# A mixture of experts of a decoder, its routed tokens sorted into blocks, the low halves of the weights made by GpSimd

**Profiler page.** The page is one execution under the profiler, slowest core; times in us unless marked ns, Lnnn a source line. Parts: engine busy times, 40 slices in busy tenths (PEclk is TensorE's granted clock), DMA queues, the critical chain, the costliest instruction groups (busy, mean ns, idle before and its releaser), DMA issues. The chain is left out here.

```text
span 2478.5 us, 34599 instructions
## 1 busy us (share of the span) xinstructions
PE 1936.0 (78%) x12585; PEld 1728.8 (70%) x12585; DVE 1535.8 (62%) x2153; ACT 1174.1 (47%) x2037; POOL 841.5 (34%) x387
## 2 busy tenths in 40 slices
PE   4656666556799759999999987996999619999990
PEld 2445465556799749888888976885889508888880
DVE  4989999898566663543534445665776514545445
ACT  4676768565455424434344433333444305555550
POOL 3988887975100050220211003442333260000005
PEclk8787878768899969999999998998999759999995
DMA  2100011000100020000000004001000042444413
GB/s 80 34 27 34 27 34 35 26 34 9 39 10 9 14 101 1 35 2 35 35 1 1 1 21 142 0 0 40 10 9 4 8 165 99 134 132 133 141 59 105
DMA packets 52275, 113.03 MB, mean 46 GB/s; under 512 B 9216, under 2 KB 35200, under 8 KB 46656
## 3 DMA queue, kind: packets, MB, share of 16 engines
q1 hardware_dynamic: 41024, 95.06, 11.4%
q0 software_dynamic: 3072, 8.39, 1.0%
q10 hardware_dynamic: 8064, 8.00, 0.9%
HBM read 89.28 MB, written 22.15 MB: 45 GB/s over the span
## 5 line engine op out<-in xcount | busy, mean ns | idle before, releaser
L87 PE MATMUL e_a<-e_w_lo,e_hid_hi 128*128 128x256 f32 x1248 | 352.8, 283 | 12.2 <-DVE e_hid_lo L1497 12.2
L1497 DVE TENSOR_TENSOR e_hid_lo<-e_hid,e_hid_hi 128x512 fp32r<-128x512 f32 x192 | 170.3, 892 | 309.2 <-ACT e_hid_hi L1427 308.9
L88 PE MATMUL e_a<-e_w_hi,e_hid_lo 128*128 128x256 f32 x1248 | 352.1, 282 | 0.0
L89 PE MATMUL e_a<-e_w_hi,e_hid_hi 128*128 128x256 f32 x1248 | 351.6, 282 | 0.0
L1420 ACT ACTIVATE e_hid<-e_u,e_b_now 128x512 f32<-128x512 f32 x192 | 132.6, 691 | 339.5 <-PE e_u L89 299.4
L382 PE MATMUL m_ps_t<-ident,m_h 128*128 128x128 f32 x512 | 102.3, 365 | 213.3 <-DVE m_h L684 183.2
L87 PE MATMUL e_u<-e_xnt_lo,e_w_hi 128*128 128x512 f32 x624 | 253.0, 405 | 18.0 <-ACT e_hid L1420 9.7
L87 PEld LDWEIGHTS e_a<-e_w_lo,e_hid_hi 128*128 128x128 f32 x1248 | 236.9, 190 | 29.0 <-DVE e_hid_lo L1497 14.7
L88 PE MATMUL e_u<-e_xnt_hi,e_w_lo 128*128 128x512 f32 x624 | 248.6, 398 | 0.0
L89 PE MATMUL e_u<-e_xnt_hi,e_w_hi 128*128 128x512 f32 x624 | 247.8, 397 | 0.0
L88 PEld LDWEIGHTS e_a<-e_w_hi,e_hid_lo 128*128 128x128 f32 x1248 | 236.8, 190 | 11.6
(11 more groups left out here) (344 smaller groups left out, 4927.8 us busy)
## 6 DMA issues: line engine op xcount, KB each, us to landing
e_raw<-in_e_W SPq DMA_DIRECT2D x42, 1024.0 KB, 5.0
m_b_all<-m_rows SPq DMA_DIRECT2D x32, 512.0 KB, 3.6
sorted_in<-zeros SPq DMA_DIRECT2D x1, 7680.0 KB, 27.6
e_block_in<-sorted_in SPq DMA_DIRECT2D x15, 512.0 KB, 6.2
sorted_out<-e_block_out ACTq DMA_DIRECT2D x15, 512.0 KB, 2.9
x_context<-in_context SPq DMA_DIRECT2D x16, 256.0 KB, 2.7
x_stream<-in_x SPq DMA_DIRECT2D x4, 512.0 KB, 4.8
out<-x_stream SPq DMA_DIRECT2D x4, 512.0 KB, 2.7
```

The costliest lines, as they stand in the source:

```text
L87: nc.tensor.matmul(out, lh, rl, start=first, stop=False, skip_group_check=skip)
L88: nc.tensor.matmul(out, ll, rh, start=False, stop=False, skip_group_check=skip)
L89: return nc.tensor.matmul(out, lh, rh, start=False, stop=last, skip_group_check=skip)
L1497: nc.vector.tensor_tensor(hid_lo[:, n % RING, :], hid[:, n % HID, :], hid_hi[:, n % RING, :].bitcast(F32), ALU.subtract).then_inc(s["hid_l ...
```

**Timings so far.**

| what | us |
|---|---|
| time, median of 3 runs | 2478.84 (2478.34 to 2485.73) |
| the profiled execution's own time | 2480.82 |
| span of the profile | 2478.5 |
| TensorE busy in the span | 1936.0 (78%) |
| VectorE, ScalarE, GpSimd busy | 1535.8, 1174.1, 841.5 |
| one load of 1024 KB of an expert's weights, from issue to landing | 5.0 |
| one transfer that clears the sorted rows (7680 KB) | 27.6 |
| one cast of 128x1024 weights to the high half, ScalarE, second mixture | 1.05 |
| one low half of 128x1024, VectorE, second mixture | 1.22 |
| one low half of 128x2048, GpSimd, first mixture | 4.75 (4.49 to 4.95) |
| four transposes of 128x128 into one bank, second mixture | 1.13 |
| the router's 24 matmuls of 512 columns, second mixture, busy | 10.0 |

**Reference program.**

```
expert(e, n) = relu(n @ W1[e] + b1[e]) @ W2[e] + b2[e]          # 256 -> 1024 -> 256
shared = mean of 2 shared experts of every token
p      = softmax(n @ Wr + br)                                   # over 4 routed experts
routed = sum over the 2 largest p of  p[e] * expert(e, n)       # p as it is, not normalised again
x      = x + shared + routed
```

**Patch.**

`experts` is replaced by `mixture` for the first mixture. It computes the first shared expert for the four groups (blocks 0 to 3, weight set 0), then 11 blocks of 512 sorted rows (blocks 4 to 14), each with a weight set loaded for it by the expert in a table, then the second shared expert for the four groups (blocks 15 to 18, set 12): 19 blocks of eight steps. NR is (2 * 2048 + 4 * 511) // 512 = 11, the most blocks that four experts can need. Scores, ranks, counts and row numbers are computed between the steps of the first blocks; GpSimd then scatters the rows with 32 indirect transfers, and gathers the results with 32 more. For set 0 ScalarE and VectorE make the halves of the weights; for sets 1 to 12 ScalarE makes the high halves and GpSimd the low ones, in four pieces each. The clearing of the sorted rows is issued once more, in the state-space stage. All steps are unrolled.

```diff
-def clear_blocks(core, sp):
+def clear_blocks(core, sp, cleared):
     rows = core.sorted_in.rearrange("(b p) d -> p b d", p=P)
-    sp.dma_start(rows, core.zeros[:].unsqueeze(1).to_broadcast([P, rows.shape[1], DM])).then_inc(core.blocks_cleared, 16)
+    sp.dma_start(rows, core.zeros[:].unsqueeze(1).to_broadcast([P, rows.shape[1], DM])).then_inc(cleared, 16)
...
+                sp.wait_ge(s["zeros_set"], 1)
+                clear_blocks(core, sp, core.rows_cleared)
...
-def experts(core, w, name, shared, routed, softmax_first):
+def mixture(core, w, name, shared, routed):
     nc, x, ident = core.nc, core.x, core.ident
-    E, PAIRS = shared + routed, (shared + routed) // 2
+    E, TOP = routed, 2
     FF = w[f"{name}_W1"].shape[3]
     FT = FF // P
-    STEPS = 2 * GROUPS * FT
-    UP, HID, RING = 3, 3, 4
+    BT = core.block_rows
+    NR = (TOP * TILES * SEQ + E * (BT - 1)) // BT
+    NB = GROUPS + NR + GROUPS
+    STEPS = NB * FT
+    SETS = NR + 2
+    LEVELS = TILES * SEQ // BT
+    UP, HID, RING, XR = 3, 3, 4, 4
     LAG = 3
-    TOP = 2
+    FIRST_OUT = FT - 1 + LAG + 1
+    STORE_OUT = FIRST_OUT + 2
+    SCORES, COUNTS, PLACES = 11, 18, 19
+    MIX = FT * (GROUPS + NR) + FIRST_OUT + 2
+    def weight_set(n):
+        return 0 if n < GROUPS else min(n - GROUPS + 1, SETS - 1)
+    def is_routed(n):
+        return GROUPS <= n < GROUPS + NR
...
+                def load_half(q, expert, half):
+                    if q:
+                        sp.wait_ge(s["w_split"], 4 * q - 2 + 2 * half)
+                    raw_b, name_w, name_b, sem = ((b_1, "W1", "b1", s["w1_loaded"]), (b_2, "W2", "b2", s["w2_loaded"]))[half]
+                    sp.dma_start(raw[half][:], w[f"{name}_{name_w}"][expert].squeeze(0)).then_inc(sem, 16)
...
+                def load_rows(i):
+                    if i >= 2:
+                        sp.wait_ge(s["turned"], KT * (GROUPS + i - 2) + KT)
+                    sp.dma_start(block_in[:, i % 2], rows_of(core.sorted_in, i)).then_inc(s[f"block_loaded_{i % 2}"], 16)
+                load_half(0, slice(0, 1), 0)
+                sp.dma_start(w_r[:, :, 0:E], w[f"{name}_Wr"]).then_inc(s["small_loaded"], 16)
+                load_half(0, slice(0, 1), 1)
...
+                sp.wait_ge(s["table_ready"], 1)
+                for i in range(NR):
+                    e = sp.value_load(owner[0:1, i:i + 1], min_val=0, max_val=E - 1)
+                    load_set(i + 1, bass.ds(e + shared, 1))
+                    if i == 0:
+                        sp.wait_ge(s["sorted_ready"], 16 * TOP * TILES)
+                        load_rows(0)
+                    if i + 1 < NR:
+                        load_rows(i + 1)
+                load_set(SETS - 1, slice(1, 2))
...
+                pool.wait_ge(core.rows_cleared, 16)
+                pool.wait_ge(s["rows_ready"], 1)
+                for t in range(TILES):
+                    for c in range(TOP):
+                        nc.gpsimd.indirect_dma_start(core.sorted_in, bass.IndirectOffsetOnAxis(ap=row[:, c, t:t + 1], axis=0),
+                                                     y[:, t, :], None).then_inc(s["sorted_ready"], 16)
+                for q in range(1, SETS):
+                    for part in range(4):
+                        pool.wait_ge(s["w_high"], 4 * q + part + 1)
+                        hi, lo = (w_1 if part < 2 else w_2)[q % 2]
+                        size = hi.shape[1] // 2
+                        cut = slice(part % 2 * size, (part % 2 + 1) * size)
+                        nc.gpsimd.tensor_tensor(lo[:, cut], raw[part // 2][:, cut], hi[:, cut].bitcast(F32),
+                                                ALU.subtract).then_inc(s["w_split"], 1)
+                for j in range(2):
+                    pool.wait_ge(s[f"out_stored_{j}"], 16 * ((NR + 1 - j) // 2))
+                pool.wait_ge(s["w_split"], 4 * SETS)
+                for g in range(GROUPS):
+                    if g >= 2:
+                        pool.wait_ge(s["mixed"], g - 1)
+                    for t in range(GB):
+                        for c in range(TOP):
+                            nc.gpsimd.indirect_dma_start(
+                                fetched[g % 2][:, TOP * t + c, :], None, core.sorted_out[0:NR * BT, :],
+                                bass.IndirectOffsetOnAxis(ap=row[:, c, g * GB + t:g * GB + t + 1], axis=0)
+                            ).then_inc(s[f"fetched_{g % 2}"], 16)
...
-                with pe.Fori(0, PAIRS) as e2:
-                    for n in range(STEPS + LAG):
-                        if n < STEPS:
-                            j, g, f = group_of(n)
-                            if n % (GROUPS * FT) == 0:
-                                pe.wait_ge(s["w_split"], 2 + 4 * e2 + 2 * j + 1)
...
+                    if m == 0:
+                        turn(1, 0)
+                        turn(1, 1)
+                        turn(2, 0)
+                    if m == 2:
+                        turn(2, 1)
+                        turn(3, 0)
+                        turn(3, 1)
+                    if m == 4:
+                        pe.wait_ge(s["router_ready"], 2)
+                        for g in range(3):
+                            route(g)
+                    if m == 6:
+                        route(3)
+                    if m == 9:
+                        turn_logits()
+                    if m == COUNTS:
+                        pe.wait_ge(s["router_ready"], 3)
+                        count()
+                    if GROUPS <= n + 1 < NB and f in (1, 3):
+                        turn(n + 1, f // 2)
...
+                for part in range(2):
+                    weights_high(0, part)
+                for k in range(KT):
+                    high(0, k)
...
+                    if GROUPS <= n + 1 < NB and f in (2, 4):
+                        high(n + 1, f // 2 - 1)
+                    if changes(n) and f >= 4:
+                        weights_high(weight_set(n + 1), f - 4)
...
+                    if is_routed(n):
+                        i = n - GROUPS
+                        if i >= 2:
...
+                        for h in range(2):
+                            last = nc.vector.tensor_tensor(
+                                block_out[:, i % 2, 2 * h:2 * h + 2, :],
+                                ps_a[n % 2][h][:].rearrange("p (t d) -> p t d", d=DM),
+                                b_2[:, weight_set(n) % 4, :].unsqueeze(1).to_broadcast([P, 2, DM]), ALU.add)
...
-                dve.sem_inc(s["hid_low"], HID)
-                dve.sem_inc(s["acc_taken"], 2)
...
+                for m in range(STEPS + FIRST_OUT - FT + 1):
+                    n, f = divmod(m, FT)
...
+                    if m == 1:
+                        low(1, 0)
+                        low(1, 1)
+                    if m == 2:
+                        low(2, 0)
+                    if m == 3:
+                        low(2, 1)
+                        low(3, 0)
+                    if m == 4:
+                        low(3, 1)
...
+                    if m == SCORES:
+                        scores()
+                    if m == SCORES + 2:
+                        probabilities()
+                    if m == SCORES + 3:
+                        ranks()
+                    if m == SCORES + 4:
+                        choices()
+                    if m == PLACES:
+                        places()
...
+                    for g in range(GROUPS):
+                        for c in range(TOP):
+                            if m == MIX + 3 * g + c:
+                                mix(g, c)
...
-        experts(core, w, "e0", shared=2, routed=4, softmax_first=True)
+        mixture(core, w, "e0", shared=2, routed=4)
```

More of the change, by code:

```diff
@@ L1255, in experts @@
         hid_hi, hid_lo = sb("hid_hi", [P, RING, GT], F32R), sb("hid_lo", [P, RING, GT], F32R)
[L1256 to L1259, removed]
+        score, excess, rank, place = (sb(n, [P, TILES, E]) for n in ("score", "excess", "rank", "place"))
@@ new lines, in mixture @@
+        best = sb("best", [P, TILES])
+        above, equal = (sb(n, [P, TILES, E, E]) for n in ("above", "equal"))
+        upper_h, ones = sb("upper_h", [P, P], BF16), sb("ones", [P, P], BF16)
+        chosen = sb("chosen", [P, TILES + 1, E], BF16)
+        choice = sb("choice", [P, TOP, TILES, E])
+        gate = sb("gate", [P, TOP, TILES])
+        used, start, end = (sb(n, [P, E]) for n in ("used", "start", "end"))
+        full = sb("full", [P, E, LEVELS])
+        earlier = sb("earlier", [P, E, E])
@@ L1263, in experts, with rows_of, bank, changes @@
         ps_r = ps("r")
[L1264 to L1268, removed]
-        s = core.stage_sems(name + "_", names)
-        SMALL = 5
-        def group_of(step):
-            return step // (GROUPS * FT), step // FT % GROUPS, step % FT
+        early = [ps_r, ps_a[1][0], ps_a[1][1]]
+        counts = ps_r[:, TILES * E:(2 * TILES + 1) * E].rearrange("p (t e) -> p t e", e=E)
```

(194 more changed lines are left out.)

295 lines of the change are left out of this document (136 added, 159 removed).

**Outcome.** The edit saved 3.4% of the run time.

The changed kernel takes 2396.82 us (median of 4 runs, 2393.05 to 2399.5), the kernel before 2481.14 us in the same comparison (2478.34 to 2485.73). The ratio is 0.9657, with a 95% interval of 0.9636 to 0.9679: 84 us faster. The profiled execution took 2399.5 us, its span is 2397.4 us.

The account below looks back on a forecast made before the run. TensorE was taken to bound the first mixture: steps and wait of 506 us against 557, with the earlier start 91 us less, minus 8 us for GpSimd's splits, gave 2396 us, range 2370 to 2430.

Parts of the forecast that it names:

- Step pace: First mixture: TensorE bounds it at 2.91 us a step over 192 steps (556.7 us); the change leaves 152 steps.
- The first 32 steps: First mixture's opening steps: 90 us at the old pace plus some 20 us for turns and router products.
- The 120 later steps: Rest of the first mixture: 3.05 us each, 366 us, with gathering and mixing hidden under the last four blocks.
- Start ahead of the gates: Before the first mixture's steps: first low half of the hidden layer near 878 us, not 918, 40 us gained.
- The wait for the sorted block: TensorE asks for block 4 at step 25, near 970; it can be turned at about 1000: 30 us idle.
- GpSimd's splits give back 8 us: First mixture: GpSimd's 48 half-length weight pieces slow low halves beside them, costing 8 us of the gain.
- The way to the other side: VectorE's stalls reach TensorE, 8 us at each of 12 weight changes, about 2490 us; slower had chance 0.04.
- Clearing the rows: Clearing of the sorted rows, 27.6 us, should hide in the first stage.

**Why the prediction was right in its sum, and where a step missed.**

**The main cause.** The time fell because the first mixture multiplies 19 blocks of 512 tokens in place of 24: 152 steps and not 192, at 2.82 us of TensorE each. With two more blocks put in, the kernel took 47.7 us more (2444.5 against 2396.8 us), and its steps 24.8 us a block. The 89.5 us that the stage lost in the two profiles add up like this:

| term | us | from |
|---|---|---|
| 40 steps fewer, 2.82 us each | -112.8 | regular step spacing, both kernels |
| steps of before above 2.82 us: 556.7 - 191 x 2.82 | -18.1 | trace before |
| first step sooner: 55.4 to 15.4 us behind the first tile | -39.9 | both traces |
| turns, router products and slower clock among the first 32 steps | +15.7 | steps shorter by this and the wait, once the routing stands ahead |
| turns of routed and last blocks, the rest of the 507.4 us | +30.1 | trace after |
| TensorE waits for the first sorted block | +35.8 | trace after |
| end of the stage | -0.3 | both traces |

Two thirds of the 30.1 us are TensorE's waits for VectorE's low half of a block's own tokens, 1.3 us at a block (20.3 us in all in the kernel with the routing first).

**Step pace.** The prediction took 2.91 us a step from the kernel before and laid it all to TensorE. TensorE's own pace there was 2.82 us, and most of the 18.1 us above it were idle time of TensorE (what waited for what: us in total, times, the longest):

```profile
PE e_a L87 <- DVE e_hid_lo L1497: 12.2, 9, 1.9
PE e_u L87 <- issue: 3.9, 2, 2.0
```

The first row is low halves of the hidden layer that GpSimd's pieces held up. The second stands at the two turns of the loop, which the unrolled steps no longer have. The first 32 steps of the changed kernel were put at 90 us "at the old pace" (32 x 2.91 would be 93, 32 x 2.82 is 90) and 20 us for turns and router products; together they took 105.3 us (881.9 to 1023.0 without the wait). The 120 later steps were put at 366 us from the second mixture's 3.05 us, and from the start of step 32 (1023.0) to the last (1389.3) it is 366.3 us.

**Start ahead of the gates.** Forty microseconds were forecast and 39.9 measured, but only 22 of them for the reason given. With the routing back ahead of the steps the first low half still came 37.7 us behind the first tile and not 55.4. So not waiting for the gates gives 22 us; the other 18 us are a prologue that is itself shorter. In the kernel before GpSimd split weights in that stretch. VectorE's normalising of four tiles took 9.02 us beside it, and twelve take 4.5 us with GpSimd nearly idle there. The scores and ranks were held in the same way. Here are three instructions of the kernel before, then the same three with the routing first and no piece beside them (start us, us, instruction):

```profile
902.23 3.77 DVE L1469 TENSOR_TENSOR e_score<-e_excess,e_best 128x64 f32<-128x64 f32 x1
906.03 3.72 DVE L1477 TENSOR_TENSOR e_above<-e_score 128x256 f32<-128x256 f32 x1
909.68 4.71 DVE L1478 TENSOR_TENSOR e_equal<-e_score 128x256 f32<-128x256 f32 x1
```

```profile
892.92 0.22 DVE L1582 TENSOR_TENSOR e_score<-e_excess,e_best 128x64 f32<-128x64 f32 x1
893.18 0.42 DVE L1588 TENSOR_TENSOR e_above<-e_score 128x256 f32<-128x256 f32 x1
893.53 0.42 DVE L1589 TENSOR_TENSOR e_equal<-e_score 128x256 f32<-128x256 f32 x1
```

These three alone are 11.1 us longer in the kernel before, in a chain that its first step waited for. The prediction read the 53 us ahead of the steps as work and did not see this; that the 40 came out is luck.

**The wait for the sorted block.** Thirty microseconds were forecast, from row numbers at 952 and a block ready at 1000, asked for at 970. Measured were 948.5, 995.4 and 959.6, a wait of 35.8 us. TensorE asked for the block 77.7 us behind the first low half and not 92. The quicker pace explains 2 us of this (25 x 0.09). More comes from two other places: TensorE had begun the first step's products at 874.2, 7.7 us ahead of that low half, and the router's 24 matmuls covered 5.9 us of its time in place of 10.0 (that figure added up rows that overlap). With half of the scatter left out the wait fell to 15.6 us and the time by 22.3 us, so GpSimd's issue of 1.26 us a transfer is what sets its length.

This also means that the early start did not pay: the steps began sooner, but the row numbers came later. With scores, counts and places ahead of the first step the kernel took 2362.8 us, 34 us less (29 of them in this stage's profile). The prediction had both terms, 40 gained and 30 lost, and did not see that they hang together.

There is a second way to most of this that no run tested. The program asks for the first sorted block in step 25, and its own steps begin at step 32. When the wait ended at 995.4, TensorE went on with steps of the block before, which need nothing of the sorted rows: six steps of 2.82 us, by estimate 17 us of work that a later turn would put into the wait.

**The step that missed: GpSimd's splits give back 8 us.** They cost nothing in the changed kernel. TensorE never waited for a low half of the hidden layer, and with the low halves of the weights made by VectorE the time was the same (2396.7 us). The way to the other side, stalls of 8 us at each of the 12 changes of weights, did not come about either (12 x 8 on top of 2388 us would be 2484, not 2490). The pieces do hold VectorE; here are GpSimd's pieces and VectorE's rows of the kernel before, then the same of the changed one (start us, us, instruction, idle before; "x3" and "x4" are several instructions together):

```profile
1009.90 3.93 POOL L1312 TENSOR_TENSOR e_w_hi<-e_raw,e_zero 128x2048 fp32r<-128x2048 f32 x1 [95.79 <-PE e_a L89]
1013.90 4.95 POOL L1315 TENSOR_TENSOR e_w_lo<-e_raw,e_w_hi 128x2048 fp32r<-128x2048 f32 x1
1018.81 4.05 POOL L1312 TENSOR_TENSOR e_w_hi<-e_raw,e_zero 128x2048 fp32r<-128x2048 f32 x1
1022.94 4.91 POOL L1315 TENSOR_TENSOR e_w_lo<-e_raw,e_w_hi 128x2048 fp32r<-128x2048 f32 x1
```

```profile
1015.32 4.08 DVE L1497 TENSOR_TENSOR e_hid_lo<-e_hid,e_hid_hi 128x512 fp32r<-128x512 f32 x1 [0.94 <-ACT e_hid_hi L1427]
1019.32 1.65 DVE L1518 SCALAR_TENSOR_TENSOR x_stream<-e_a,e_gates,x_stream 128x256 f32<-128x256 f32 x4
1021.09 7.90 DVE L1497 TENSOR_TENSOR e_hid_lo<-e_hid,e_hid_hi 128x512 fp32r<-128x512 f32 x3
```

```profile
1110.01 10.87 POOL L1387 TENSOR_TENSOR e_w_lo<-e_raw,e_w_hi 128x1024 fp32r<-128x1024 f32 x4 [14.04 <-ACT e_w_hi L1511]
```

```profile
1111.34 1.63 DVE L1722 TENSOR_TENSOR e_hid_lo<-e_hid,e_hid_hi 128x512 fp32r<-128x512 f32 x1 [0.92 <-ACT e_hid_hi L1538]
1112.90 0.68 DVE L1590 TENSOR_TENSOR e_xnt_lo<-e_r,e_xnt_hi 128x512 fp32r<-128x512 f32 x1
1114.16 1.63 DVE L1722 TENSOR_TENSOR e_hid_lo<-e_hid,e_hid_hi 128x512 fp32r<-128x512 f32 x1 [0.59 <-ACT e_hid_hi L1538]
1116.98 1.63 DVE L1722 TENSOR_TENSOR e_hid_lo<-e_hid,e_hid_hi 128x512 fp32r<-128x512 f32 x1 [1.19 <-ACT e_hid_hi L1538]
```

Before, four pieces in a row cover 18 us, each longer than a step. The four low halves and the work between them take 13.7 us (1015.3 to 1029.0), where four steps take 11.3, and TensorE waited 12.2 us for such low halves in all. After, the four pieces of a change cover 10.9 us, and each low half that they hold is over 0.6 to 1.2 us before the next is due. Longer pieces alone change little: with two whole pieces of 128x2048, 4.6 us each and 1.0 us apart, the time was 2395.9 us. That an unbroken row of such long pieces did the harm before fits this, but no run put one into the changed kernel, so it is argued and not shown. "SBUF: two separate sides" in the Trainium skill's SBUF — State Buffer says that GpSimd and a VectorE instruction with two operands in SBUF take the same pair of ports, the whole instruction long. The trace agrees: a low half with both operands in SBUF takes 1.63 us in place of 0.69 beside a piece, and one with an operand in PSUM 0.68.

**Clearing the rows.** It was to hide in the first stage. The first mixture began at 862.9 us before, and between 863.2 and 866.4 us in the six kernels that clear there. Of the 3.5 us in the profile compared above, 2.5 had been lost before the clearing was issued at 35.6 us: a row of VectorE that stood at 27.25 us before stands at 29.79. About 1 us is left for the clearing.

**Why the sum still fits.** In part this is luck. The steps and the wait were forecast at 110, 30 and 366 us, 506 in all, and measured 105.3, 35.8 and 366.3, 507.4 in all: the first two errors cancel. The whole was 91 less 8 us. The stage gave 89.5, and the stretches before and behind it took 8.3 us more in this pair of profiles. Most of that is scatter between profiles: from self-attention to the end, the same code took between 993.7 and 1002.4 us in the seven of them. So the 8 us that the splits did not cost were made up by a difference of the same size that has nothing to do with them.

**What to carry to other kernels.**

Work that only prepares data for a later block should be timed from the block that needs it, backwards: here starting the matmuls 22 us sooner pushed the row numbers back and cost a 36 us standstill, and doing the routing first was 34 us faster. When a stage is bound by TensorE, count its blocks: each routed block was worth 24.8 us, and taking 59 us of work off VectorE between the steps was worth nothing. A term that rests on one engine holding another needs the slack of what waits behind it: low halves of 3.4 us were free when the next engine had several steps in hand, and the same kind of hold cost 11 us in three instructions ahead of the kernel before's first step, where nothing was in hand.

**What the runs showed of the hardware.**

- A GpSimd subtraction of 128x1024 takes 2.40 us at the least and 2.86 us at the median, VectorE's own 1.22 us. The Trainium skill's GPSIMD Engine Reference, "Key points", puts VectorE at about twice GpSimd's speed for elementwise work, and the trace agrees (a factor of 2.0 to 2.3).
- A VectorE instruction of 128x64 that takes 0.22 us by itself took 3.77 us beside GpSimd's pieces of 128x2048.
- Indirect transfers of 128 rows of 1 KB are issued one every 1.26 us, for scatter and gather alike. Leaving out 16 of them shortened the wait behind them by 20.2 us, 16 x 1.26.
- After 36 us without a matmul the granted clock was at 0.50 for another 5 us of dense work (995 to 1000) and 0.95 on average from 1000 to 1012. In the kernel with the routing first, which has no such gap, it was 1.00 from 905 to 1358.
